# Four graph attention layers on one core: three merged stages per batch, and triangular pair sums in layer 1

**Profiler page.** The page is one execution under the profiler, slowest core; times in us unless marked ns, Lnnn a source line. Parts: engine busy times, 40 slices in busy tenths (PEclk is TensorE's granted clock), DMA queues, the critical chain, the costliest instruction groups (busy, mean ns, idle before and its releaser), DMA issues. The chain is left out here.

```text
span 3621.0 us, 100815 instructions
## 1 busy us (share of the span) xinstructions
PE 3029.5 (84%) x33073; PEld 1524.9 (42%) x33073; DVE 3100.2 (86%) x10082; ACT 2869.4 (79%) x6882; POOL 1068.0 (29%) x890
## 2 busy tenths in 40 slices
PE   4688889888888888889888888888888888888775
PEld 2243453534445353443534435353443534445352
DVE  2789989798897988989898897988989898998955
ACT  1578969788796987969788796987979788797955
POOL 5533150423405142150423305142150524311010
PEclk7899999899999998999999999999999999999986
DMA  0000000000000000000000000000000000000000
GB/s 29 15 5 13 5 6 13 9 13 5 17 5 6 13 5 17 5 6 13 9 13 5 17 5 6 13 5 17 5 6 13 9 13 5 5 2 5 2 5 3
DMA packets 27563, 32.59 MB, mean 9 GB/s; under 512 B 2024, under 2 KB 18800, under 8 KB 26992
## 3 DMA queue, kind: packets, MB, share of 16 engines
q1 hardware_dynamic: 26992, 25.38, 2.2%
HBM read 21.18 MB, written 4.19 MB: 7 GB/s over the span
## 5 line engine op out<-in xcount | busy, mean ns | idle before, releaser
L536 ACT ACTIVATE relu_s<-y_t 128x256 f32<-128x256 f32 (+1 forms) x3328 | 1569.1, 554 | 191.9 <-PE bank L937 177.5
L855 DVE TENSOR_SCALAR relu_s<-y_t 128x288 f32<-128x288 f32 (+1 forms) x4864 | 1573.0, 382 | 130.4 <-PE bank L937 99.3
L937 PE MATMUL bank<-relu_s,slot_w 128*32 128x288 f32 (+1 forms) x16384 | 1243.9, 419 | 7.6 <-DVE relu_s L855 6.1
L937 PEld LDWEIGHTS bank<-relu_s,slot_w 128*32 128x32 f32 x16384 | 429.2, 113 | 678.1 <-DVE relu_s L855 251.6
L332 POOL TENSOR_TENSOR rstde<-var_epse,half 128x4 f32<-128x4 f32 x32 | 37.7, 1177 | 1583.3 <-DVE var_epse L673 1583.3
L656 DVE CUSTOM_DVE_ANT_0 ul<-ul,bank 128x512 f32<-128x512 f32 x576 | 390.0, 677 | 76.4 <-ACT ul L507 75.1
L511 ACT ACTIVATE ul<-ul,nmaxl 128x512 f32<-128x512 f32 x576 | 444.4, 771 | 9.6 <-DVE nmaxl L656 9.2
L507 ACT ACTIVATE ul<-bank,ci 128x512 f32<-128x512 f32 x576 | 415.6, 721 | 31.3 <-PE bank L937 28.4
L937 PE MATMUL bank<-partsl,pick 96*128 96x512 bf16 x576 | 234.0, 406 | 121.7 <-DVE nmaxl L656 116.2
L805 DVE SCALAR_TENSOR_TENSOR acc<-ul,rinvl,acc 128x512 f32<-128x512 f32 x448 | 332.7, 743 | 0.5
L937 PE MATMUL bank<-h_t,h_ak 128*128 128x512 f32 x512 | 288.4, 649 | 26.9 <-ACT score L456 11.6
(11 more groups left out here) (168 smaller groups left out, 4446.6 us busy)
## 6 DMA issues: line engine op xcount, KB each, us to landing
adj_i<-in_adj SPq DMA_DIRECT2D x16, 1024.0 KB, 5.4
x_in<-in_x SPq DMA_DIRECT2D x16, 256.0 KB, 2.8
out<-x_out SPq DMA_DIRECT2D x16, 256.0 KB, 2.5
w_sb<-in_L_gnn_W SPq DMA_DIRECT2D x3, 64.0 KB
ak_row<-in_L_gnn_a SPq DMA_DIRECT2D x4, 0.5 KB
wa_block<-in_L_gnn_Wa SPq DMA_DIRECT2D x4, 0.1 KB
a<-in_L_gnn_a SPq DMA_DIRECT2D x2, 0.5 KB
aw_sb<-in_L_gnn_a_w SPq DMA_DIRECT2D x1, 8.0 KB
```

The lines of the kernel that those rows point to most:

```text
L536: s.activation(relu_s[:, i, 0:WINS[q]], y_t[:, q * GROUP:q * GROUP + WINS[q]], ACT.Relu, bias=y_t[:, q * GROUP + i:q * GROUP + i + 1]).the ...
L855: v_.tensor_scalar(relu_s[:, i, 0:WINS[q]], y_t[:, q * GROUP:q * GROUP + WINS[q]], y_t[:, q * GROUP + i:q * GROUP + i + 1], 0.0, ALU.add, ...
L937: return T.matmul(o, l, r, start=start, stop=stop, skip_group_check=True)
```

**Old kernel.**

| what | us | share of the span |
|---|---|---|
| median of the timed runs | 3626.94 | |
| the profiled execution | 3622.91 | |
| its span | 3621.0 | |
| VectorE (DVE) busy | 3100.2 | 86% |
| TensorE (PE) busy | 3029.5 | 84% |
| ScalarE (ACT) busy | 2869.4 | 79% |
| GpSimd (POOL) busy | 1068.0 | 29% |

**Reference program.**

```python
h = jnp.maximum(_layernorm(x), 0.0); x = x + L0(h, adj, a_0, a_1, a_2, a_3)
h = jnp.maximum(_layernorm(x), 0.0); x = x + L1(h, adj, W, Wa)
h = jnp.maximum(_layernorm(x), 0.0); x = x + L2(h, adj, W, a_w, a_b)
h = jnp.maximum(_layernorm(x), 0.0); x = x + L3(h, adj, W, a1, a2)
...
# L0: four bilinear scores, chosen by adj == 1..4, leaky_relu, softmax, times h
# L1:
x = (node_feat @ W).reshape(b, n, h, hid).transpose(0, 2, 1, 3)
s = leaky_relu(x[:, :, :, None, :] + x[:, :, None, :, :], 0.2)
e = jnp.einsum('bhijk,hk->bhij', s, Wa)
e = jnp.where(adj_mtx[:, None, :, :] > 0, e, -jnp.inf)
xp = jnp.einsum('bhij,bhjd->bhid', softmax(e), x)
# L2: 8 heads of additive scores, softmax each, mean of heads times h; L3: 1 head, elu
```

**Patch.** The program becomes periods, in each of which every engine merges three stages by planned times: `early` (layer 0 and the projections of layer 1) of batch b+1, `middle` (pair sums and rows of layer 1) of batch b with a tail in the next period, and `late` (layers 2 and 3) of batch b-1. Pair sums cover the upper triangle: group q sums nodes from 32q on. One pass now holds one head and four rows on the partitions, in a ring of six rounds; the last three groups use one VectorE instruction for four heads and a second set of products. The sums come out in order, so there is one copy (`take`), then mirroring, masking, exponentials, turning and products of the rows while later groups are summed. Row sums of the softmax in layers 0, 1 and 3 come from a column of ones beside the values. Masks and the applying of the layer norms move from GpSimd to VectorE, and the mask for the late stage is copied by a DMA.

```diff
-WINS = [WIN if q < GROUPS // 2 else WIN - GROUP for q in range(GROUPS)]
-ACT_SHARE = 13
+PERIOD = 170.0
+BLOCKS = 13
+RING = 6
+DVE_SHARE = 9
+SHARES = 16
+def width(q):
+    return NODES - GROUP * q
...
+def merged(chains):
...
+    while waiting:
+        at, n, chain = min(waiting)
+        waiting.remove((at, n, chain))
+        at = next(chain, None)
+        if at is not None:
+            waiting.append((at, n, chain))
...
@@ VectorE
-            def relus(b, slot):
...
-                for c in range(4):
-                    if not ON_ACT[4 * rnd + c]:
-                        i = c * ROUNDS + rnd
-                        v_.tensor_scalar(relu_s[:, i, 0:WINS[q]], y_t[:, q * GROUP:q * GROUP + WINS[q]],
-                                         y_t[:, q * GROUP + i:q * GROUP + i + 1], 0.0, ALU.add,
-                                         ALU.max).then_inc(relu_dve, 1)
+            def relus(k, odd):
...
+                        since(dve, rounds_done, ring_wait(k, r))
+                        if q < BLOCKS:
+                            for h in range(H1):
+                                if on_dve(H1 * r + h):
+                                    v_.tensor_scalar(relu_s[:, r % RING, h, 0:w], y4[odd][:, h, GROUP * q:NODES],
+                                                     y_bias[odd][:, h, r:r + 1], 0.0, ALU.add,
+                                                     ALU.max).then_inc(relu_dve, 1)
+                        else:
+                            v_.scalar_tensor_tensor(
+                                relu_s[:, r % RING, :, 0:w],
+                                y_bias[odd][:, :, r:r + 1].broadcast_to([P, H1, w]), -1.0,
+                                y4[odd][:, :, GROUP * q:NODES], ALU.mult, ALU.max).then_inc(relu_dve, 1)
+            def masks(k, odd):
...
+                v_.tensor_scalar(mask_one[:, :, :], adj_i, 1, 1.0, ALU.is_equal,
+                                 ALU.subtract).then_inc(masks0_ready, 1)
+                for n in range(1, KINDS):
+                    yield MASKS0[n]
+                    v_.tensor_scalar(is_kind[:, n - 1, :, :], adj_i, n + 1, None,
+                                     ALU.is_equal).then_inc(masks0_ready, 1)
...
+            def join(k, odd, tail):
...
+                    v_.reciprocal(rinv1[:, t, :], out4[:, :, HID]).then_inc(recip1_ready, 1)
...
+            def period(b, odd):
+                chains = []
+                if has(b, -1):
+                    chains += middle(b - 1, 1 - odd, True)
+                    chains += [late_fronts(b - 1, 1 - odd), late_max(b - 1), late_sums(b - 1),
+                               late_adds(b - 1, 1 - odd), final(b - 1)]
+                if has(b, 1):
+                    chains += [masks(b + 1, 1 - odd), early(b + 1, 1 - odd)]
+                if has(b, 0):
+                    chains += middle(b, odd, False)
+                merged(chains)
@@ ScalarE
-                    s.copy(d_raw[:, q % 2, 0:WINS[q]], bank[q % 2][:, 0:WINS[q]]).then_inc(raw_copied, 1)
...
+                    s.copy(e1[:, q, GROUP * q:NODES], sums_bank[q % 2][:, 0:width(q)]).then_inc(taken, 1)
@@ TensorE
-                    mm(bank[2][:, 0:WINS[q]], reorder[:, :], d_raw[:, q % 2, 0:WINS[q]]).then_inc(ord_ready, 1)
...
-                    for c in range(4):
-                        ins = mm(bank[q % 2][32 * c:32 * c + 32, 0:WINS[q]],
-                                 slot_w[:, rnd, :, :].rearrange("p h s -> p (h s)"),
-                                 relu_s[:, c * ROUNDS + rnd, 0:WINS[q]], rnd == 0, rnd == ROUNDS - 1)
+                        for h in range(H1):
+                            ins = mm(sums_bank[q % 2][HID * h:HID * (h + 1), 0:width(q)], slot_w[:, h, m, :],
+                                     relu_s[:, r % RING, h, 0:width(q)], m == 0, q < BLOCKS and m == ROUNDS - 1)
```

More of the change, by code:

```diff
@@ L32 @@
 BIG = 3.0e38
+ITEMS2 = H2 * TILES
+ITEMS = ITEMS2 + TILES
+VALS = DIM + 2
+HEADV = HID + 2
 def lift(slope):
     return (1.0 - slope) / slope
[L46 to L55, removed]
@@ new lines, with on_dve, places @@
+BLOCKS = 13
+RING = 6
+LAG = 3.0
+LAST = 164.0
+HEAVY = 24.0, 126.0
+RATE = 0.55
+DVE_SHARE = 9
+SHARES = 16
+def width(q):
+    return NODES - GROUP * q
+def on_dve(n):
+    return (n * DVE_SHARE) % SHARES < DVE_SHARE
+def places():
+    cost = [2 * (170 + 0.69 * width(q)) if q < BLOCKS else max(3.1 * width(q), 200) for q in range(GROUPS)]
+    total, done, out = ROUNDS * sum(cost), 0.0, []
+    a, z = HEAVY
+    whole = a + (z - a) * RATE + (LAST - z)
+    for q in range(GROUPS):
+        for m in range(ROUNDS):
+            at = whole * done / total
+            if at > a:
+                at = a + (at - a) / RATE
+            if at > z:
+                at = z + (at - z) * RATE
+            out.append(max(at, out[-1] + (0.65 if q < BLOCKS else 0.5) if out else 0.0))
+            done += cost[q]
+    return out
@@ new lines @@
+RELUS = places()
+ADDS = []
+for q in range(GROUPS):
+    for m in range(ROUNDS):
+        at = RELUS[ROUNDS * q + m]
+        ADDS.append(max(at + (LAG if q < BLOCKS else 2.0), ADDS[-1] + 0.05 if ADDS else 0.0))
+TAKE = [ADDS[ROUNDS * q + ROUNDS - 1] + 2.0 for q in range(GROUPS)]
+MIRROR = [at + 1.5 for at in TAKE]
+MASKED = []
+for q in range(GROUPS):
+    MASKED.append(max(TAKE[q] + 3.0, MASKED[-1] + 2.2 if q else 0.0))
+MASK = [max(MASKED[q] - 2.2, MASKED[q - 1] + 1.0 if q else 0.0) for q in range(GROUPS)]
@@ new lines @@
+EXPS = [at + 1.5 for at in MASKED]
+TURNS = [at + 1.5 for at in EXPS]
+COPIES = [at + 1.3 for at in TURNS]
+ATTEND = [COPIES[PER_TILE * t + PER_TILE - 1] + 1.3 for t in range(TILES)]
+JOIN = [at + 2.0 for at in ATTEND]
+NORM0 = 2.0
+TURN0 = NORM0 + 9.0
+TILE0 = [20.0 + 26.5 * t for t in range(TILES)]
+SCORE, RELU0, MAX0, EXP0, PT0, PTC0, ATT0, ADD0 = 4.0, 15.5, 17.0, 18.5, 20.0, 21.5, 23.0, 25.0
+MASKS0 = [4.0 + 1.5 * n for n in range(KINDS)]
+MASK1 = 10.5
+NORM1 = TILE0[-1] + 27.0
+TURN1 = NORM1 + 9.0
@@ new lines, with clear @@
+Y4 = [TURN1 + 3.5 + 3.0 * h for h in range(H1)]
+YBIAS = Y4[-1] + 3.0
+VEC1 = YBIAS + 3.0
+YROW = VEC1 + 3.0
+PARTS1 = YROW + 3.5
+def clear(at, held, span):
+    moved = True
+    while moved:
+        moved = False
+        for first, last in held:
+            for shift in (-PERIOD, 0.0, PERIOD):
+                if at < last + shift + 0.1 and at + span > first + shift - 0.1:
+                    at, moved = last + shift + 0.2, True
+    return at
+TURN_HELD = list(zip(TURNS, COPIES))
+VALUE_HELD = list(zip(ATTEND, JOIN))
@@ new lines @@
+NORM2 = 18.0
+STEP2 = 2.5
+TURN2 = clear(NORM2 + 8.5, TURN_HELD, 2.0)
+VEC2 = clear(TURN2 + 3.5, VALUE_HELD, 1.3)
+PROJ2 = clear(VEC2 + 3.0, VALUE_HELD, 1.5)
+PARTS2 = clear(PROJ2 + 4.0, VALUE_HELD, 1.5)
+ITEM = [PARTS2 + 3.0 + STEP2 * n for n in range(ITEMS2)]
+RELU2, MAX2, EXP2, RECIP2, SUM2 = 1.5, 2.85, 4.5, 6.2, 6.5
+PT = [clear(ITEM[H2 * t + H2 - 1] + 8.0, TURN_HELD, 1.5) for t in range(TILES)]
+ATT = [clear(at + 3.0, VALUE_HELD, 2.0) for at in PT]
+NORM3 = ATT[-1] + 2.5
+TURN3 = clear(NORM3 + 6.5, TURN_HELD, 1.3)
@@ L74 @@
+FINAL = ADD[-1] + 0.5
 class Uses:
@@ L111, in since, with in_part, relu_counts, ring_wait @@
         engine.wait_ge(semaphore, value)
[L114 to L123, removed]
+def merged(chains):
+    waiting = []
+    for n, chain in enumerate(chains):
+        at = next(chain, None)
[4 more added lines that the diff above has]
+        waiting.remove((at, n, chain))
+        at = next(chain, None)
+        if at is not None:
+            waiting.append((at, n, chain))
+def in_part(table, tail):
+    return [(n, at - PERIOD * tail) for n, at in enumerate(table) if (at >= PERIOD) == tail]
+STARS = [(q, m) for q in range(BLOCKS) for m in range(ROUNDS)]
+def relu_counts():
+    act, dve, acts, dves = 0, 0, [], []
+    for q in range(GROUPS):
+        for m in range(ROUNDS):
+            if q < BLOCKS:
+                n = sum(on_dve(H1 * (ROUNDS * q + m) + h) for h in range(H1))
+                act, dve = act + H1 - n, dve + n
+            else:
+                dve += 1
+            acts.append(act)
+            dves.append(dve)
+    return acts, dves
+BY_ACT, BY_DVE = relu_counts()
+def ring_wait(k, r):
+    if r >= RING:
+        return k * SUMS + r - RING + 1
+    last = max(n for n in range(SUMS) if n % RING == r % RING)
+    return (k - 1) * SUMS + last + 1
 def build(nc, x, adj, a_k, w1, wa, w2, a_w, a_b, w3, a1, a2, out):
@@ L248, in build, with bank_free @@
         elu_in = sem("elu_in"); elu_exp = sem("elu_exp"); x4_ready = sem("x4_ready")
         block = ctx.enter_context(nc.Block())
-        spread_f = e1[:, 0, :]
+        TURN_FREE = {"middle": (row_copied, ROW_USES), "late": (turn_free, TURN_USES)}
+        VALUE_FREE = {"middle": (attend_free, ATTEND_USES), "late": (value_free, VALUE_USES)}
+        def bank_free(engine, table, free, stage, name, k):
+            which, later = use_before(table, stage, name, k)
+            if which is not None:
```

(190 more changed lines are left out.)

1196 lines of the change are left out of this document (528 added, 668 removed).

**After the run.** Change in run time: -6.1%.

The kernel after takes 3408.6 us (median; 3402.72 to 3412.99) where the kernel before, on the same chip, takes 3626.68 us: a ratio of 0.9392, with a 95% interval of 0.9367 to 0.9417. It is 218 us faster.

A forecast was written before the change was run, and what follows sets the result against it. VectorE, with the waits of a fixed order around it, was taken to bound the kernel: 16 x 190 us of work, 16 x 10 us idle and 150 us filling and emptying gave 3350 us; predicted 3370 us, between 3170 and 3600.

The forecast's parts named there:

- the 190 us of its sum: VectorE's work in a steady batch, expected at 188 to 193 us and entered as 16 x 190.
- the 10 us: VectorE's idle time in a steady batch, expected to fall from 23 to about 10 us through merging.
- The third term: Filling and emptying of the pipeline: some 150 us of idle before and after the batches.
- The change hardly lightens VectorE: VectorE's work per batch: rectified sums 98.3 to 96 us, masks and normalizations added, copies and scalings gone; 188 to 193 us.
- So the gain must come from idle time: Merging relus, rows and late layers cuts VectorE's steady idle from 23 to about 10 us; a batch takes 200 to 203.
- the wait that the prediction pointed at: VectorE idle while layer 1's rows are finished and no rectified sums flow; much of about 23 us a batch.
- stay below that: ScalarE and TensorE lose more work than they gain and stay below VectorE's 188 to 193 us a batch.
- The other side: Single banks and a fixed merge stall all three stages: 32 us idle a batch, near 3780 us; chance of slower 0.17.

**Why the prediction was right in its time and wrong in its reason.**

The prediction was 3370 us, 3170 to 3600, faster; 3408.6 us were measured. Two of its steps were wrong, and the errors nearly cancel: VectorE's work in a batch came out 12.5 us under the 190 us of its sum, the idle time 15.4 us over the 10 us. That the time came so near is luck. The third term, some 150 us of idle time ahead of the first rectified sum and behind the last, was right (99.3 and 47.8 us).

**Main cause.** A steady batch is VectorE's work plus some 24 us in which it waits. The work fell from 192.4 to 177.5 us a batch, the waiting stayed (23.8 and 25.4 us), and the batch fell from 216.2 to 202.9 us. Of the lost work 9.9 us were VectorE's instructions being held up beside GpSimd's, and 4.5 us the fixed price of the rectified sums (`relu(y_j + y_i)`) that it no longer has to start, as they are fewer and wider. That the work sets the time was shown by putting work back: with GpSimd loaded about as it was before (1170.2 us busy in all, 1068.0 before), by instructions that nothing waits for, VectorE's batch rose by 9.5 us of work and the kernel from 3408.6 to 3556.1 us; with 45 of VectorE's instructions a batch cut in two it rose by 5.6 us and the kernel to 3484.1 us. And with GpSimd's masks cut short in the kernel before, in its old order, VectorE's batch fell by 5.2 us of work, its idle time stayed (24.1 us), and that kernel took 109 us less.

**"The change hardly lightens VectorE", with 188 to 193 us of work a batch expected.** This step failed: it was 177.5 us. The prediction carried the 98.3 us a batch of rectified sums over by columns, to 96 us; they became 85.2 us (1363.1 us in 16 batches: 604.9 and 606.5 us in the two large groups, 151.7 us in the short ones). What it took for the price of a column held two other things. One is GpSimd: sums of 288 columns took 497 ns in the mean while GpSimd worked and 358 ns alone, and one beside a mask copy of 1.96 us took 1.99 us. These hold-ups were 9.9 us a batch with those of other instructions, and ended when masks and norms left GpSimd. The other is the fixed price of an instruction: from 128 to 512 columns a sum grows from 279 to 480 ns, so 0.52 ns a column and some 210 ns ahead of it, of which part overlaps with its neighbour; cutting 45 sums a batch in two cost 124 ns for each added instruction. With 258 instructions for 304, the sums free of hold-ups went from 1434.5 us (1573.0 less 138.5) to 1363.1 us, 4.5 us a batch less. The rest of the work came out even, near enough as predicted: masks 6.1 us a batch (predicted 6 to 11), norms 4.4 (4), joining 3.0 (3), against the copies and scalings that are gone.

The Trainium skill states the mechanism on "SBUF — State Buffer", under "Who interferes with whom": VectorE and GpSimd share one pair of ports as an exclusive lock, taken by VectorE's two-port modes and, against GpSimd's reads, by instructions with two SBUF inputs. For the sums the trace agrees: the one beside the copy ended 0.17 us behind it, while row masking, with one input in PSUM, took 680 ns beside GpSimd and 681 ns alone. For two SBUF inputs the kernels before and after show nothing, as none of the 448 additions of layer 2 ran beside a GpSimd instruction. With GpSimd loaded again 432 of them did, and took 781 ns in the mean and at most 989 ns, for 752 ns alone; so, unlike what an exclusive lock would give, they did not wait out the added instructions of 1310 ns. Where the addition had started first it was GpSimd's instruction that took longer: 1773 ns in the mean of 66, for 1176 ns where it ran beside neither an addition nor a sum (GpSimd's durations are rough in this profile).

**"So the gain must come from idle time", with 23 us a batch falling to about 10.** This step failed too: 25.4 us remain. The merging did end the wait that the prediction pointed at: idle time ahead of the masking of rows fell from 69.4 to 4.1 us over the run. But new waits took its place: for ScalarE's scores of layers 2 and 3 (122.8 us for 75.1) and for TensorE ahead of rectified sums (151.8 us for 99.3). With the rows of layer 1 planned behind the sums, and the same work, idle time was 37.8 us a batch and the kernel took 3613.2 us, nearly the time of before. So in the new kernel the flow of rows during the sums is worth 12.4 us of idle time a batch against that plan, though it brought the idle time no lower than it was in the old order. It also ended the kernel sooner: from the last sum to the end it takes 109.9 us instead of 157.6, and 138.4 us with the rows planned behind.

**ScalarE and TensorE "stay below that".** Right, but barely for TensorE: they are busy for 2779.8 and 2841.3 us, VectorE for 2851.6. Putting as many products back on TensorE as reordered the sums before cost 53.6 us, by 3.2 us of VectorE idle a batch, so TensorE has little room. ScalarE's work fell from 178.8 to 173.2 us a batch, and no run puts that back, so a share of ScalarE in the gain is not excluded. TensorE's granted clock, 0.94 of full speed in steady batches before and 0.96 after, is not what the gain followed: it stayed at 0.96 with GpSimd loaded and with VectorE's sums cut in two, where 147.5 and 75.5 us were lost.

**The other side.** That one bank per chain and a fixed merge would stall all stages was not borne out: idle time rose by 1.6 us a batch, not by 9.

**What stays open.** Why the new waits are as long as the old ones. VectorE's idle time hardly moved in five of the six other kernels (21.6 to 28.6 us a batch), and no run shortens one of its waits alone. The effects of undoing single parts (GpSimd's load 147.5 us, VectorE's longer instructions 75.5, TensorE's lighter products 53.6, the flow of rows 204.6) add to more than the gain, as the change also added work (masks, norms, joins) and as parts depend on each other; they are not shares.

**What to carry to other kernels.**

Split an engine's time into work and waiting per repetition, and ask of each change which of the two it moves; here both loads put on VectorE in the new kernel came back in the time nearly one to one, and the order of the work moved the waiting most (12.4 us a batch). Before carrying a duration over by columns, look at its spread and at what else runs beside it: a mean can hold another engine's hold-ups and a fixed price per instruction. Work moved to an idle GpSimd is not free for VectorE: 62.9 us a batch of it cost VectorE 9.5 us.

**What the runs showed of the hardware.**

- A VectorE sum from SBUF to SBUF can last as long as the GpSimd instruction beside it: 1.99 us beside a copy of 1.96 us, for a sum that takes 358 ns alone.
- Comparing 2048 int32 columns takes VectorE 1.22 us; GpSimd took 1.54 us for 512. The Trainium skill's page "VectorE: DVE Perf Modes", under "The perf-mode tier table", gives 1227 ns for 2048 fp32 columns in SBUF at twice the base rate; these int32 inputs agree.
- On GpSimd the same comparison took 306 ns for 32 columns (with the masks cut short) and 1544 ns for 512, about 2.6 ns a column, in the mean beside VectorE's work.
